# Graph aggregation with a residual and layer norm: a rebuilt last block of rows (768 of them projected from high and low parts, two products and the root at the end rearranged)

## The chip, the cores and the metric

The kernel runs on one core of a Trainium2 chip. The metric is the device time of one execution in microseconds (us); each kernel is run several times and the median is compared. The engines that matter are TensorE (PE in the rows; its weight loads are PEld), VectorE (DVE), ScalarE (ACT) and the DMA queues that SyncE (SPq) and ScalarE (ACTq) issue.

## What is computed

N is 4096 rows, C is 256 features, all in float32. adj is sparse in its values, but dense as an array.

```python
support = x @ weight                                  # [4096, 256] @ [256, 256]
gnn = (1.0 - t) * support + t * (adj @ support)       # adj [4096, 4096]
y = x + gnn
out = (y - mean(y)) / sqrt(var(y) + 1e-5)             # over the 256 features
```

The kernel uses that both products are linear: it first makes z = (1-t) x + t (adj @ x), transposed with features on the partitions, and then projects it, y = x + z @ weight.

## The kernel before

**Tiling.** The 4096 output rows are worked in four passes q = 0 to 3 of 1024 rows (eight tiles of 128 rows, r = 0 to 7). In a pass, the contraction over 4096 runs in 16 pieces k of two tiles each. A piece of adj is a load of 1 MB into one of three buffers adj_raw, as four blocks of 512 columns: A11 and A12 belong to the first half of the rows (r = 0 to 3), A21 and A22 to the second (r = 4 to 7). LAST is 13, so the last three pieces are k = 13, 14 and 15.

**Numbers in two parts.** TensorE multiplies a reduced float32 fast. So each operand is split into a high part (a copy into the reduced type, by ScalarE: `high`, L271 to L279) and a low part (the original less the high part, by VectorE: `low`, L420 and L425), and each product is three matmuls: high by high, low by high, high by low (`three`, L642). adj_hi and adj_lo have four slots; `used` counts the slots that TensorE has finished, `hi_made` and `lo_made` the parts made. The function `order` computes the count for each (q, k) that others wait for.

**Pieces with seven products.** In some pieces (SEVEN; in the last pass k = 3, 5, 7, 9, 11) seven products of combined blocks take the place of eight (`seven`). Part of them is gathered in the joint bank, `joint(q)`. After the last of these (k = 11), ScalarE copies one product (`keep_p1`, L311) and VectorE adds the products into z (`drain`, L462 to L476, ends with v_made). In the code both stand in the iteration k = 13.

**The end of a pass.** For q = 0 to 2 the projection of pass q lies inside the next pass: z is finished from the banks, split, and projected with three matmuls per product (`project`, L712). Row sums with x, statistics, variance, root, reciprocal, one Newton step (half_vr, half_vrr, rstd, shift) and normalization follow spread over the pieces, beside the next pass's matmuls.

**The last pass** has nothing to lie beside. There TensorE's program, written out by hand, is: pieces 13 to 15 for A11 and A12 (512 columns); the same for A21 and A22, first half of the columns (ROWS_A, that is r = 4 and 5); float32 products of rows 0 to 3 (`project_last`, L747, straight from z and w_raw, no parts); then A21 and A22 for ROWS_B (r = 6 and 7), by halves h of the features, with the float32 products of rows 4 and 5 and the first-half products of rows 6 and 7 put between; last the second-half products of rows 6 and 7. `last_place(r)` says which bank holds row tile r. VectorE finishes z in steps (`last_z`, L599) as `last_y_made` allows, adds x (L506, L623), takes statistics (L515), and makes variance (L520 to L530) and scale and shift (L536 to L547) for rows 0 to 3 and later for rows 4 to 7; ScalarE takes the roots (L316), normalizes rows 0 to 3, 5 and 7 (L319), and VectorE rows 4 and 6 (L605). Three stores leave: rows 0 to 3, 4 to 5, 6 to 7.

Each engine runs its own instructions strictly in the written order.

## Time and profile before

| | |
|---|---|
| median of three runs | 377.88 us (377.87 to 377.88) |
| profiled execution, device time | 377.67 us |
| its span in the profile | 375.9 us |
| TensorE busy (matmul) | 365.5 us, 97% |
| VectorE busy | 317.2 us, 84% |
| ScalarE busy | 201.7 us, 54% |
| granted TensorE clock, mean | 0.995 of full |

The span is the time from the first to the last instruction in the profile; the device time has another 1.8 us around it. A busy share is an average over the whole span and says little of the last 35 us, which are read by themselves in the rows below.

### The profile page before, as it was taken

To read this page: it belongs to the slowest core of one execution; us is meant where nothing else is said; L and a number is where in the kernel's file an instruction comes from. 1 tells how busy PE (TensorE), PEld (TensorE's weight loads), DVE (VectorE), ACT (ScalarE), POOL (GpSimd) and SP (SyncE) were. 2 spreads that over 40 slices of the span, in tenths; PEclk is the share of its full clock that TensorE was granted. 3 is DMA by queue.
4 is the path that set the end of the run, shared out by engine and by line. 5 is a ranking of instruction groups with operands and counts; after the bars stand their busy time and mean duration, and the time that the engine had idled before them with its cause. 6 is when DMAs were issued, how large, how long until landed. Compare 5 with 4: busy or idle time off the path is not lost.

```text
span 375.9 us, 4240 instructions
## 1 busy us (share of the span) xinstructions
PE 365.5 (97%) x1698; PEld 303.6 (81%) x1698; DVE 317.2 (84%) x354; ACT 201.7 (54%) x187; POOL 0.2 (0%) x4
## 2 busy tenths in 40 slices
PE   8999999999999999999999999999999999999991
PEld 4878888788898888888898888888889888887990
DVE  4978799999989988858999998985998998959274
ACT  4776567742636786544524587555162578634012
POOL 0000000000000000000000000000000000000000
PEclk9999999999999999999999999999999999999997
DMA  7999865668363785586535577659326468580002
GB/s 215 399 414 375 330 228 194 208 247 303 136 253 139 268 316 175 213 312 228 223 122 191 221 291 295 220 187 377 144 98 235 157 264 335 224 304 31 2 0 112
DMA packets 18867, 84.42 MB, mean 225 GB/s; under 512 B 2208, under 2 KB 2720, under 8 KB 10656
## 3 DMA queue, kind: packets, MB, share of 16 engines
q1 hardware_dynamic: 17696, 79.70, 57.8%
q10 hardware_dynamic: 1152, 4.46, 3.1%
q8 instruction: 13, 0.21, 0.2%
q14 instruction: 6, 0.05, 0.0%
HBM read 79.95 MB, written 4.19 MB: 224 GB/s over the span
## 4 chain that ended last, share of the span: by engine, by line
PE 89%; DVE 4%; DMA 3%; SPq 2%; ACT 1%; issue 0%; ACTq 0%; DVEq 0%
PE banks L642 83%; PE banks L712 5%; DMA adj_raw<-adj_cols 3%; PE banks L747 2%; SPq L222 2%; DVE adj_lo L420 1%; DVE z L462 1%; ACT adj_hi L271 1%; SPq L208 1%; ACT rows_x L319 0%; DVE rows_x L623 0%; DVE stats L515 0%; DVE adj_sum L471 0%; DVE adj_sum L466 0%; DVE adj_sum L476 0%
## 5 line engine op out<-in xcount | busy, mean ns | idle before, releaser
L420 DVE TENSOR_TENSOR adj_lo<-adj_raw,adj_hi 128x2048 fp32r<-128x2048 f32 x61 | 138.9, 2286 | 20.2 <-ACT adj_hi L271 15.3
L642 PE MATMUL banks<-adj_hi,x_hi 128*128 128x512 f32 (+1 forms) x400 | 153.9, 385 | 1.2 <-DVE adj_lo L420 1.0
L642 PE MATMUL banks<-adj_lo,x_hi 128*128 128x512 f32 (+1 forms) x400 | 153.1, 383 | 0.0
L642 PE MATMUL banks<-adj_hi,x_lo 128*128 128x512 f32 (+1 forms) x400 | 153.1, 383 | 0.0
L271 ACT ACTIVATE adj_hi<-adj_raw 128x2048 fp32r<-128x2048 f32 x41 | 78.2, 1914 | 47.5 <-PE banks L642 22.2
L642 PEld LDWEIGHTS banks<-adj_hi,x_hi 128*128 128x128 f32 x400 | 75.2, 188 | 17.1 <-issue 1.7
L642 PEld LDWEIGHTS banks<-adj_hi,x_lo 128*128 128x128 f32 x400 | 75.2, 188 | 14.7
L642 PEld LDWEIGHTS banks<-adj_lo,x_hi 128*128 128x128 f32 x400 | 75.2, 188 | 14.5
L273 ACT ACTIVATE adj_hi<-adj_raw 128x1024 fp32r<-128x1024 f32 x20 | 21.2, 1060 | 33.0 <-PE banks L642 31.7
L279 ACT ACTIVATE adj_hi<-adj_sum 128x1536 fp32r<-128x1536 f32 x20 | 29.8, 1489 | 15.7 <-PE banks L642 15.7
L425 DVE TENSOR_TENSOR adj_lo<-adj_sum,adj_hi 128x1536 fp32r<-128x1536 f32 x20 | 35.0, 1752 | 1.7 <-ACT adj_hi L279 1.7
L642 PE MATMUL banks<-adj_hi,f_hi 128*128 128x512 f32 x80 | 31.1, 389 | 0.0
L642 PE MATMUL banks<-adj_lo,f_hi 128*128 128x512 f32 x80 | 31.1, 389 | 0.0
L642 PE MATMUL banks<-adj_hi,f_lo 128*128 128x512 f32 x80 | 31.1, 389 | 0.0
L395 DVE TENSOR_TENSOR adj_sum<-adj_raw 128x1024 f32<-128x1024 f32 x20 | 24.4, 1221 | 6.6 <-DMA adj_raw<-adj_cols 6.5
L276 ACT ACTIVATE adj_hi<-adj_raw 128x1024 fp32r<-128x1024 f32 x20 | 21.0, 1048 | 5.3 <-DVE adj_raw L401 5.3
L319 ACT ACTIVATE rows_x<-rows_x,shift,rstd 128x256 f32<-128x256 f32 x30 | 15.6, 587 | 3.8 <-DVE shift L547 3.4
L642 PEld LDWEIGHTS banks<-adj_hi,f_hi 128*128 128x128 f32 x80 | 15.0, 188 | 3.1
L642 PEld LDWEIGHTS banks<-adj_hi,f_lo 128*128 128x128 f32 x80 | 15.0, 188 | 3.1
L642 PEld LDWEIGHTS banks<-adj_lo,f_hi 128*128 128x128 f32 x80 | 15.0, 188 | 3.1
L299 ACT ACTIVATE adj_hi<-z 128x1024 fp32r<-128x1024 f32 x6 | 6.4, 1062 | 20.2 <-DVE z L485 20.0
L398 DVE TENSOR_TENSOR adj_sum<-adj_sum,adj_raw 128x512 f32<-128x512 f32 x20 | 13.8, 692 | 0.7
(67 smaller groups left out, 276.5 us busy)
## 6 DMA issues: line engine op xcount, KB each, us to landing
adj_raw<-adj_cols SPq DMA_DIRECT2D x61, 1024.0 KB, 4.9
rows_x<-x_rows SPq DMA_DIRECT2D x31, 256.0 KB, 6.2
z<-x_cols SPq DMA_DIRECT2D x16, 256.0 KB, 5.2
adj_raw<-adj_cols SPq DMA_DIRECT2D x12, 256.0 KB, 6.7
out<-rows_x ACTq DMA_DIRECT2D x3, 1024.0 KB, 4.1
out<-rows_x ACTq DMA_DIRECT2D x1, 512.0 KB, 2.6
out<-rows_x ACTq DMA_DIRECT2D x2, 256.0 KB, 2.0
rows_x<-x_rows ACTq DMA_DIRECT2D x2, 128.0 KB, 4.7
```

The source lines that it names most:

```text
L222: sp.dma_start(adj_raw[:, k, b, :], adjt[0, k, :, b, :]).then_inc(head_landed[k][b], 16)
L271: nc.scalar.activation(adj_hi[:, s, :, :], adj_raw[:, n % RAW, :, :], ACT.Copy).then_inc(hi_made, 1)
L273: nc.scalar.activation(adj_hi[:, s, A11:A22 + 1, :], adj_raw[:, n % RAW, A11:A22 + 1, :], ACT.Copy).then_inc(hi_made, 1)
L276: nc.scalar.activation(adj_hi[:, s, A21:A12 + 1, :], adj_raw[:, n % RAW, A21:A12 + 1, :], ACT.Copy).then_inc(hi_made, 1)
L279: nc.scalar.activation(adj_hi[:, (s + 1) % SLOTS, 0:3, :], adj_sum[:, :, :], ACT.Copy).then_inc(hi_made, 1)
L319: nc.scalar.activation(rows_x[:, r, :], rows_x[:, r, :], ACT.Identity, bias=shift[:, r:r + 1], scale=rstd[:, r:r + 1]).then_inc(norm_made, 1)
L395: nc.vector.tensor_tensor(mixed[:, SA:SB + 1, :], raw[:, A21:A21 + 1, :].broadcast_to((P, 2, COLS)), raw[:, A11:A22 + 1, :], ALU.subtract) ...
L398: nc.vector.tensor_tensor(mixed[:, SC, :], mixed[:, SA, :], raw[:, A22, :], ALU.subtract).then_inc(sum_steps, 1)
L420: nc.vector.tensor_tensor(adj_lo[:, s, :, :], adj_raw[:, n % RAW, :, :], adj_hi[:, s, :, :].bitcast(F32), ALU.subtract).then_inc(lo_made, 1)
L425: nc.vector.tensor_tensor(adj_lo[:, s, 0:3, :], adj_sum[:, :, :], adj_hi[:, s, 0:3, :].bitcast(F32), ALU.subtract).then_inc(lo_made, 1)
L642: mm = nc.tensor.matmul(ps, wp, ap[:, s, b, cols], start=(first and i == 0), stop=(last and i == 2))
L712: mm = nc.tensor.matmul(direct(q)[:, r // 2, r % 2 * C:(r % 2 + 1) * C], zp[:, s, b, rows], wp[:, feats], start=(h == 0 and i == 0), stop= ...
```

## The change

Five edits, all in the last pass.

1. **Low parts of k = 14 and 15 in halves.** In place of `low`, `low_part` makes A11 and A12 (R1_BLOCKS) of k = 14 ahead of the drain, then behind the drain A11 and A12 of k = 15, then A21 and A22 (R2_BLOCKS) of each. ScalarE makes the high part of k = 14 ahead of keep_p1. TensorE's waits count accordingly.
2. **Rows 0 to 5 (768 rows) projected from parts.** z of the first half of rows, and of ROWS_A, is split into a free slot (Z_SLOT) by ScalarE and VectorE; TensorE projects six row tiles in one run of 36 matmuls, ahead of all ROWS_B accumulation.
3. **First-half products of rows 6 and 7** move from between the ROWS_B matmuls to behind them.
4. **Rows 0 to 5 share** one variance, one scale and shift, and one store; VectorE normalizes rows 4 and 5.
5. **Rows 6 and 7** get mean and variance from an aggregation instruction (bn_aggr); ScalarE takes the root of a quarter of variance plus eps, with a pointer as bias; two correction steps and one reciprocal give 1/std, and the normalization subtracts the mean and multiplies.

```diff
+            elif q == PAIRS - 1 and k > LAST:
+                n_slot, n_hi, n_lo = n_slot + 1, n_hi + 1, n_lo + 2
...
+Z_SLOT = (SLOT[PAIRS - 1, PIECES - 1] + 1) % SLOTS
...
-                    high(q, k)
+                    if q < PAIRS - 1 or k != LAST + 1:
+                        high(q, k)
+                    if q == PAIRS - 1 and k == LAST:
+                        high(q, LAST + 1)
...
-            root(PAIRS - 1, slice(0, HALF))
+            act.wait_ge(used, SLOT[PAIRS - 1, LAST - 1] + 1)
+            act.wait_ge(last_z_made, 1)
+            nc.scalar.activation(adj_hi[:, Z_SLOT, 0:2, :], z[:, 0:2, :], ACT.Copy).then_inc(hi_made, 1)
+            act.wait_ge(last_z_made, 2)
+            nc.scalar.activation(adj_hi[:, Z_SLOT, 2:4, ROWS_A], z[:, 2:4, ROWS_A], ACT.Copy).then_inc(hi_made, 1)
+            row = (PAIRS - 1) * ROW_TILES
+            root(PAIRS - 1, slice(0, 6))
             act.wait_ge(shift_made, PAIRS)
-            for r in range(HALF):
+            for r in range(4):
                 normalize(r)
-            act.wait_ge(norm_made, (PAIRS - 1) * ROW_TILES + 4)
-            row = (PAIRS - 1) * ROW_TILES
-            act.dma_start(out_v[:, row * C:(row + 4) * C],
-                          rows_x[:, 0:4, :].rearrange("p r f -> p (r f)")).then_inc(last_stored[0], 16)
-            root(PAIRS, slice(HALF, ROW_TILES))
-            act.wait_ge(shift_made, PAIRS + 1)
-            for n in range(1, 3):
-                rows = slice(2 + 2 * n, 4 + 2 * n)
-                normalize(rows.stop - 1)
-                act.wait_ge(norm_made, (PAIRS - 1) * ROW_TILES + 4 + n)
-                act.wait_ge(last_norm_made, n)
-                act.dma_start(out_v[:, (row + rows.start) * C:(row + rows.stop) * C],
-                              rows_x[:, rows, :].rearrange("p r f -> p (r f)")).then_inc(last_stored[n], 16)
+            act.wait_ge(norm_made, row + 4)
+            act.wait_ge(last_norm_made, 2)
+            act.dma_start(out_v[:, row * C:(row + 6) * C],
+                          rows_x[:, 0:6, :].rearrange("p r f -> p (r f)")).then_inc(last_stored[0], 16)
+            act.wait_ge(quarter_eps_made, 1)
+            act.wait_ge(last_moments_made, 2)
+            nc.scalar.activation(last_half_std[:, :], last_moments[:, :, 1], ACT.Sqrt, bias=quarter_eps[:, 0:1],
+                                 scale=0.25).then_inc(last_half_std_made, 1)
+            act.wait_ge(last_norm_made, 4)
+            act.dma_start(out_v[:, (row + 6) * C:(row + 8) * C],
+                          rows_x[:, 6:8, :].rearrange("p r f -> p (r f)")).then_inc(last_stored[1], 16)
             act.wait_ge(stored, (PAIRS - 1) * 16)
-            for n in range(3):
+            for n in range(2):
...
+            def low_part(k, blocks):
+                n, s = (PAIRS - 1) * PIECES + k, SLOT[PAIRS - 1, k] % SLOTS
+                dve.wait_ge(hi_made, HI[PAIRS - 1, k])
+                nc.vector.tensor_tensor(adj_lo[:, s, blocks, :], adj_raw[:, n % RAW, blocks, :],
+                                        adj_hi[:, s, blocks, :].bitcast(F32), ALU.subtract).then_inc(lo_made, 1)
...
+            nc.vector.memset(quarter_eps[:, :], 0.25 * EPS).then_inc(quarter_eps_made, 1)
...
-                    low(q, k)
+                    if q < PAIRS - 1 or k <= LAST:
+                        low(q, k)
+                    if q == PAIRS - 1 and k == LAST:
+                        low_part(LAST + 1, R1_BLOCKS)
+                    if q == PAIRS - 1 and k == LAST + 1:
+                        low_part(LAST + 2, R1_BLOCKS)
+                        low_part(LAST + 1, R2_BLOCKS)
+                    if q == PAIRS - 1 and k == LAST + 2:
+                        low_part(LAST + 2, R2_BLOCKS)
...
             dve.wait_ge(v_made, PAIRS)
             last_z(direct(q)[:, 0:2, :], slice(0, 2), ALL_ROWS, 1).then_inc(last_z_made, 1)
+            dve.wait_ge(hi_made, HI[q, PIECES - 1] + 1)
+            nc.vector.tensor_tensor(adj_lo[:, Z_SLOT, 0:2, :], z[:, 0:2, :], adj_hi[:, Z_SLOT, 0:2, :].bitcast(F32),
+                                    ALU.subtract).then_inc(lo_made, 1)
             last_z(direct(q)[:, 2:4, :], slice(2, 4), ROWS_A, 2).then_inc(last_z_made, 1)
             last_z(direct(q)[:, 2:4, :], slice(2, 4), ROWS_B, 2).then_inc(part_made, 1)
+            dve.wait_ge(hi_made, HI[q, PIECES - 1] + 2)
+            nc.vector.tensor_tensor(adj_lo[:, Z_SLOT, 2:4, ROWS_A], z[:, 2:4, ROWS_A],
+                                    adj_hi[:, Z_SLOT, 2:4, ROWS_A].bitcast(F32), ALU.subtract).then_inc(lo_made, 1)
             sums(q, (0, 1))
             statistics(q, slice(0, 4))
-            variance(q, q, slice(0, 4))
             sums(q, (2,))
+            statistics(q, slice(4, 6))
+            variance(q, q, slice(0, 6))
             dve.wait_ge(part_made, 1)
             last_z(joint(q)[:, 0:1, :], slice(2, 3), ROWS_B, 3).then_inc(last_z_made, 1)
-            scale_and_shift(q, slice(0, 4))
-            statistics(q, slice(4, 6))
+            scale_and_shift(q, slice(0, 6))
             last_z(joint(q)[:, 1:2, :], slice(3, 4), ROWS_B, 4).then_inc(last_z_made, 1)
+            dve.wait_ge(shift_made, PAIRS)
+            last_norm(4, rstd[:, 4:5], shift[:, 4:5], ALU.mult, ALU.add)
+            last_norm(5, rstd[:, 5:6], shift[:, 5:6], ALU.mult, ALU.add)
             for r in (6, 7):
                 dve.wait_ge(projected, (PAIRS - 1) * (BLOCKS - 1) + 3 + r - 5)
                 nc.vector.tensor_tensor(rows_x[:, r, :], last_place(r), rows_x[:, r, :], ALU.add).then_inc(sum_made, 1)
             dve.wait_ge(sum_made, PAIRS * BLOCKS + 1)
             statistics(q, slice(6, 8))
-            variance(q, q + 1, slice(4, 8))
-            scale_and_shift(q + 1, slice(4, 8))
-            dve.wait_ge(shift_made, PAIRS + 1)
-            last_norm(4)
-            last_norm(6)
+            for i in range(2):
+                dve.wait_ge(stats_made, q * ROW_TILES + 7 + i)
+                nc.vector.bn_aggr(last_moments[:, i, :], stats[:, 6 + i, :]).then_inc(last_moments_made, 1)
+            dve.wait_ge(last_moments_made, 2)
+            nc.vector.tensor_scalar(last_quarter[:, :], last_moments[:, :, 1], 0.25, 0.25 * EPS, ALU.mult,
+                                    ALU.add).then_inc(last_quarter_made, 1)
+            dve.wait_ge(last_half_std_made, 1)
+            nc.vector.reciprocal(last_rough[:, :], last_half_std[:, :]).then_inc(last_rough_made, 1)
+            dve.wait_ge(last_quarter_made, 1)
+            dve.wait_ge(last_rough_made, 1)
+            for i in range(2):
+                nc.vector.scalar_tensor_tensor(out=last_std[:, i:i + 1], in0=last_quarter[:, i:i + 1],
+                                               scalar=last_rough[:, i:i + 1], in1=last_half_std[:, i:i + 1],
+                                               op0=ALU.mult, op1=ALU.add).then_inc(last_std_made, 1)
+            dve.wait_ge(last_std_made, 2)
+            nc.vector.reciprocal(last_rstd[:, :], last_std[:, :]).then_inc(last_rstd_made, 1)
+            dve.wait_ge(last_rstd_made, 1)
+            for i in range(2):
+                last_norm(6 + i, last_moments[:, i, 0:1], last_rstd[:, i:i + 1], ALU.subtract, ALU.mult)
...
             for k in last:
-                pe.wait_ge(lo_made, LO[q, k])
+                pe.wait_ge(lo_made, LO[q, LAST] + k - LAST)
                 mm = plain(q, k, (A11, A12))
             mm.then_inc(last_y_made, 1)
             for k in last:
+                pe.wait_ge(lo_made, LO[q, PIECES - 1] - (PIECES - 1 - k))
                 mm = plain(q, k, (A21, A22), ROWS_A)
             mm.then_inc(last_y_made, 1)
-            for r in range(4):
-                mm = project_last(r, range(HALVES), 1)
+            pe.wait_ge(v_made, PAIRS)
+            for r in range(6):
+                pe.wait_ge(lo_made, LO[q, PIECES - 1] + 1 + r // 4)
+                rows = slice(r % 4 * P, (r % 4 + 1) * P)
+                for h in range(HALVES):
+                    feats, b = slice(h * C, (h + 1) * C), r // 4 * 2 + h
+                    for i, (zp, wp) in enumerate([(adj_hi, w_hi), (adj_hi, w_lo), (adj_lo, w_hi)]):
+                        mm = nc.tensor.matmul(last_place(r), zp[:, Z_SLOT, b, rows], wp[:, feats],
+                                              start=(h == 0 and i == 0), stop=(h == HALVES - 1 and i == 2))
                 if r % 2 == 1:
                     mm.then_inc(projected, 1)
-            pe.wait_ge(v_made, PAIRS)
             for h in range(HALVES):
                 for k in last:
                     mm = plain(q, k, (A21, A22), ROWS_B, joint(q), (h,))
-                    if k == LAST + 1:
-                        if h == 0:
-                            project_last(4, range(HALVES), 2)
-                            project_last(5, range(HALVES), 2).then_inc(projected, 1)
-                        else:
-                            pe.wait_ge(part_made, 1)
-                            project_last(6, (0,), 3)
-                            project_last(7, (0,), 3)
                 mm.then_inc(last_y_made, 1)
+            pe.wait_ge(part_made, 1)
+            project_last(6, (0,), 3)
+            project_last(7, (0,), 3)
             project_last(6, (1,), 4).then_inc(projected, 1)
             project_last(7, (1,), 4).then_inc(projected, 1)
 
```

The order of VectorE's program around the drain (adj_sum and z there are the drain's, adj_lo the low parts), before:

```order
L420 TENSOR_TENSOR adj_lo<-adj_raw,adj_hi 128x2048 [waits hi_made] x2
L466 TENSOR_TENSOR adj_sum<-adj_sum,banks 128x512 [waits p1_kept,xt_scaled,used]
L462 SCALAR_TENSOR_TENSOR z<-banks,t_col,z 128x512
L469 TENSOR_TENSOR adj_sum<-adj_sum,banks 128x512 [waits v_steps]
L471 TENSOR_TENSOR adj_sum<-adj_sum,banks 128x512 [waits v_steps]
L462 SCALAR_TENSOR_TENSOR z<-adj_sum,t_col,z 128x512
L462 SCALAR_TENSOR_TENSOR z<-adj_sum,t_col,z 128x512 [waits v_steps]
L476 TENSOR_TENSOR adj_sum<-adj_sum,banks 128x512 [waits v_steps]
L462 SCALAR_TENSOR_TENSOR z<-adj_sum,t_col,z 128x512 [waits v_steps]
L420 TENSOR_TENSOR adj_lo<-adj_raw,adj_hi 128x2048 [waits hi_made] x2
```

and now:

```order
L451 TENSOR_TENSOR adj_lo<-adj_raw,adj_hi 128x2048 [waits hi_made] x2
L432 TENSOR_TENSOR adj_lo<-adj_raw,adj_hi 128x2x512 [waits hi_made]
L497 TENSOR_TENSOR adj_sum<-adj_sum,banks 128x512 [waits p1_kept,xt_scaled,used]
L493 SCALAR_TENSOR_TENSOR z<-banks,t_col,z 128x512
L500 TENSOR_TENSOR adj_sum<-adj_sum,banks 128x512 [waits v_steps]
L502 TENSOR_TENSOR adj_sum<-adj_sum,banks 128x512 [waits v_steps]
L493 SCALAR_TENSOR_TENSOR z<-adj_sum,t_col,z 128x512
L493 SCALAR_TENSOR_TENSOR z<-adj_sum,t_col,z 128x512 [waits v_steps]
L507 TENSOR_TENSOR adj_sum<-adj_sum,banks 128x512 [waits v_steps]
L493 SCALAR_TENSOR_TENSOR z<-adj_sum,t_col,z 128x512 [waits v_steps]
L432 TENSOR_TENSOR adj_lo<-adj_raw,adj_hi 128x2x512 [waits hi_made]
L432 TENSOR_TENSOR adj_lo<-adj_raw,adj_hi 128x1024 [waits hi_made] x2
```

One half of k = 14's low part now stands ahead of the drain, and the three other halves behind it.

On TensorE, the place where the first-half products of rows 6 and 7 stood (w_raw by z), before:

```order
L642 MATMUL banks<-adj_lo,x_hi 128x256
L642 MATMUL banks<-adj_hi,x_lo 128x256
L747 MATMUL banks<-w_raw,z 128x256 [waits last_z_made,part_made]
L747 MATMUL banks<-w_raw,z 128x256 [waits last_z_made]
L642 MATMUL banks<-adj_hi,x_hi 128x256
L642 MATMUL banks<-adj_lo,x_hi 128x256
```

and the end of its program now:

```order
L705 MATMUL banks<-adj_hi,x_hi 128x256
L705 MATMUL banks<-adj_lo,x_hi 128x256
L705 MATMUL banks<-adj_hi,x_lo 128x256
L810 MATMUL banks<-w_raw,z 128x256 [waits last_z_made,part_made]
L810 MATMUL banks<-w_raw,z 128x256 [waits last_z_made] x3
```

Accumulation followed these products before; now all four stand behind the last accumulation, and nothing follows.

VectorE's last instructions, from the variance of rows 4 to 7 on, before:

```order
L520 TENSOR_TENSOR mean_sum<-stats 128x4 [waits stats_made]
L522 TENSOR_TENSOR mean_diff<-stats 128x4
L524 SCALAR_TENSOR_TENSOR squares<-stats 128x4
L527 SCALAR_TENSOR_TENSOR between<-mean_diff 128x4 [waits moments_made]
L530 SCALAR_TENSOR_TENSOR var_eps<-squares,between 128x4 [waits between_made]
L536 RECIPROCAL rough<-std 128x4 [waits std_made]
L538 SCALAR_TENSOR_TENSOR half_vr<-var_eps,rough 128x4 [waits rough_made]
L541 TENSOR_TENSOR half_vrr<-half_vr,rough 128x4 [waits half_vr_made]
L544 SCALAR_TENSOR_TENSOR rstd<-half_vrr,rough 128x4 [waits half_vrr_made]
L547 SCALAR_TENSOR_TENSOR shift<-mean_sum,rstd 128x4 [waits rstd_made]
L605 TENSOR_SCALAR rows_x<-rows_x,rstd,shift 128x256 [waits shift_made]
L605 TENSOR_SCALAR rows_x<-rows_x,rstd,shift 128x256
```

and now, from the normalization of row 5 on:

```order
L645 TENSOR_SCALAR rows_x<-rows_x,rstd,shift 128x256
L672 TENSOR_TENSOR rows_x<-banks,rows_x 128x256 [waits projected] x2
L546 BN_STATS stats<-rows_x 128x6 [waits sum_made]
L546 BN_STATS stats<-rows_x 128x6
L677 BN_AGGR last_moments<-stats 128x2 [waits stats_made] x2
L679 TENSOR_SCALAR last_quarter<-last_moments 128x2 [waits last_moments_made]
L682 RECIPROCAL last_rough<-last_half_std 128x2 [waits last_half_std_made]
L686 SCALAR_TENSOR_TENSOR last_std<-last_quarter,last_rough,last_half_std 128x1 [waits last_rough_made,last_quarter_made]
L686 SCALAR_TENSOR_TENSOR last_std<-last_quarter,last_rough,last_half_std 128x1
L690 RECIPROCAL last_rstd<-last_std 128x2 [waits last_std_made]
L645 TENSOR_SCALAR rows_x<-rows_x,last_moments,last_rstd 128x256 [waits last_rstd_made]
L645 TENSOR_SCALAR rows_x<-rows_x,last_moments,last_rstd 128x256
```

Five instructions stood between the statistics and the root, and five between the root and the normalization; now two stand ahead of the root and four behind it, with one (last_quarter) beside it.

## Rows read from the trace of the kernel before

**Rows 1.** The page, part 4: shares of the chain, by engine.
```profile
PE 89%; DVE 4%; DMA 3%; SPq 2%; ACT 1%; issue 0%; ACTq 0%; DVEq 0%
```
**Rows 2.** Timeline of TensorE; start us, us, engine, line, op, out<-in, count, [idle before].
```profile
343.24 0.39 PE L642 MATMUL banks<-adj_hi,x_hi 128*128 128x512 f32 x1
...
345.74 0.39 PE L642 MATMUL banks<-adj_hi,x_lo 128*128 128x512 f32 x1
346.36 0.50 PE L642 MATMUL banks<-adj_hi,x_hi 128*128 128x512 f32 x1 [0.24 <-DVE adj_lo L420]
```
**Rows 3.** Timeline of TensorE, from the first 256-column matmul on.
```profile
351.96 0.28 PE L642 MATMUL banks<-adj_hi,x_hi 128*128 128x256 f32 x1
...
356.27 3.62 PE L747 MATMUL banks<-w_raw,z 128*128 128x256 f32 x16
...
361.16 1.89 PE L747 MATMUL banks<-w_raw,z 128*128 128x256 f32 x8
...
366.50 0.28 PE L642 MATMUL banks<-adj_hi,x_lo 128*128 128x256 f32 x1
367.35 1.13 PE L747 MATMUL banks<-w_raw,z 128*128 128x256 f32 x4 [0.58 <-DVE z L599]
```
**Rows 4.** Timeline of VectorE, behind the last accumulation.
```profile
366.81 0.48 DVE L599 SCALAR_TENSOR_TENSOR z<-banks,t_col,z 128x256 f32<-128x256 f32 x1 [0.92 <-PE banks L642]
368.09 0.85 DVE L623 TENSOR_TENSOR rows_x<-banks,rows_x 128x256 f32<-128x256 f32 x2 [0.79 <-PE banks L747]
368.98 0.75 DVE L515 BATCH_NORM_STATS2 stats<-rows_x 128x6 f32<-128x256 f32 x2
...
370.74 0.18 DVE L536 RECIPROCAL rough<-std 128x4 f32<-128x4 f32 x1 [0.27 <-ACT std L316]
370.95 0.16 DVE L538 SCALAR_TENSOR_TENSOR half_vr<-var_eps,rough 128x4 f32<-128x4 f32 x1
...
371.74 0.73 DVE L605 TENSOR_SCALAR rows_x<-rows_x,rstd,shift 128x256 f32<-128x256 f32 x2
```
**Rows 5.** Timeline of ScalarE and its queue, the last root and store.
```profile
370.50 0.20 ACT L316 ACTIVATE std<-var_eps 128x4 f32<-128x4 f32 x1 [3.16 <-DVE var_eps L530]
...
373.38 0.34 ACTq L377 DMA_DIRECT2D out<-rows_x  x1
```
**Rows 6.** Timeline of VectorE, around the drain and the first z.
```profile
327.35 1.75 DVE L425 TENSOR_TENSOR adj_lo<-adj_sum,adj_hi 128x1536 fp32r<-128x1536 f32 x1
...
338.73 0.69 DVE L466 TENSOR_TENSOR adj_sum<-adj_sum,banks 128x512 f32<-128x512 f32 x1 [1.19 <-ACT adj_sum L311]
...
344.02 4.49 DVE L420 TENSOR_TENSOR adj_lo<-adj_raw,adj_hi 128x2048 fp32r<-128x2048 f32 x2
352.23 1.28 DVE L599 SCALAR_TENSOR_TENSOR z<-banks,t_col,z 128x1024 f32<-128x1024 f32 x1 [3.72 <-PE banks L642]
```
**Rows 7.** Timeline of ScalarE: the high part of k = 13, then keep_p1.
```profile
333.30 1.92 ACT L271 ACTIVATE adj_hi<-adj_raw 128x2048 fp32r<-128x2048 f32 x1 [3.52 <-PE banks L642]
338.00 0.60 ACT L311 ACTIVATE adj_sum<-banks 128x512 f32<-128x512 f32 x1 [2.78 <-PE banks L642]
```
**Rows 8.** The page, part 6: DMA issues, count, KB each, us to landing.
```profile
adj_raw<-adj_cols SPq DMA_DIRECT2D x61, 1024.0 KB, 4.9
...
out<-rows_x ACTq DMA_DIRECT2D x1, 512.0 KB, 2.6
```
**Rows 9.** Groups by line and shape, whole span: count, busy us, mean ns, idle before.
```profile
L319 ACT ACTIVATE rows_x<-rows_x,shift,rstd 128x256 f32<-128x256 f32 x30 | 15.6, 587 | 3.8 <-DVE shift L547 3.4 <-DVE rows_x L605 0.4
...
L506 DVE TENSOR_TENSOR rows_x<-banks,rows_x 128x512 f32<-128x512 f32 x15 | 9.8, 685 | 3.9 <-PE banks L712 2.0 <-PE banks L747 1.8
...
L493 DVE TENSOR_TENSOR adj_lo<-z,adj_hi 128x1024 fp32r<-128x1024 f32 x6 | 7.1, 1221 | 0.0
L299 ACT ACTIVATE adj_hi<-z 128x1024 fp32r<-128x1024 f32 x6 | 6.4, 1062 | 20.2 <-DVE z L485 20.0
...
L263 ACT ACTIVATE x_hi<-rows_x 128x256 fp32r<-128x256 f32 x1 | 0.4, 417 | 0.6 <-DMA rows_x<-x_rows 0.6
```
**Rows 10.** Busy time by stretch: us, PE, PEld, DVE, ACT, POOL, PEclk, DMA share, GB/s.
```profile
352.00:356.00 4.00, 4.00 (x35) 4.00 (x34) 1.28 (x1) 0.00 (x0) 0.00 (x0) 1.00 0.02 4
```

23 lines of the change are left out of this document (19 added, 4 removed).

## Prediction

> **What bounds the kernel now.** I read the chain that ended last first: TensorE holds 89% of the span [rows 1]. For the first 340 us the change edits nothing that TensorE waits for, so the question is the last 35 us, and I read those in the order of time, first TensorE, then VectorE and ScalarE. The reader is to see four things there.
>
> First, one stop. The matmuls of 512 columns start every 0.227 us (345.74 less 343.24, over 11), but the first of k=14 starts 0.62 us after the one before it, for adj_lo (L420), and the next ones are slow to get going [rows 2]. Second, TensorE then runs without a pause to the last accumulation, which starts at 366.50. In that stretch an accumulation of 256 columns takes 0.12 us (36 between 351.96 and 356.27), and a float32 product is two records of 0.216 us (16 records end 3.62 us after their first start, 8 records 1.89 us; 1.73 over 8) [rows 3]. Third, behind the last accumulation stands a serial piece: z L599 at 366.81, the last products at 367.35, the addition to row 6 at 368.09 [rows 3, 4]. Fourth, everything behind that is a chain of short steps, and none of it is TensorE: statistics, variance, root, reciprocal and correction, normalization, stores [rows 4, 5]. Each microsecond taken off either piece is a microsecond of the time, because nothing runs beside them that is longer.
>
> **The low parts in halves.** Before, VectorE drains the joint bank (338.73 to 344.1), then makes the low parts of k=14 and k=15, 4.49 us for the two [rows 6]; k=14 is done at about 346.3, where TensorE wants it at 345.74+0.227=345.97. After, the half of k=14 that comes first (A11, A12) is made ahead of the drain. It needs ScalarE's high part, now moved ahead of keep_p1, and that waits for the first product group of k=11. Nine matmuls of that piece stand between this release and the keep_p1 at 338.00, so it comes at 338.00-9x0.227=335.96; ScalarE is free at 333.30+1.92=335.22 [rows 7], and the load of this piece, which waits for the low part that ended at 327.35+1.75=329.1, takes 4.9 us [rows 6, 8]. High part to 337.88, half a low part of 1.22 us (the row of 1024 elements) [rows 9] to 339.14. Queued behind it on VectorE is the drain: it starts 0.41 us later than 338.73, and ends near 344.5. Behind keep_p1 on ScalarE is the high part of k=15, which stays in place since keep_p1's own release is 338.00. Who waits for the drain? The half of k=15 (done 345.7, wanted 348.7) and v_made (wanted after 355). So the delay costs nothing and the stop goes: 346.36-345.97=0.39. The slow restart goes too: 24 matmuls from 346.36 to 351.96 took 5.60, and 24x0.227 is 5.45, another 0.15 [rows 2]. **Term A: 0.54.** The second halves are ready by 348, wanted from 351.4. Next late thing on this path: none until the projection.
>
> **Rows 0 to 5 from high and low parts.** Removed: 12 float32 products, 24 records x 0.216 = 5.18 us. Added: 36 products of 256 columns x 0.12 = 4.32 us. **Term B: 0.86.** The entry and exit of a float32 group show as one odd start, but by their ends the groups cost just 0.216 a record, so I take nothing extra. The Trainium skill (FP8 and Floating Point Precision, TensorE Precision Notes) says that a true FP32 product makes four passes through the array and a reduced one a single pass; estimated with four passes at the 0.12 us of the short matmul here, the removed work would be 5.76 and the term 1.44, that is a time of 373.5. The two records of 0.216 disagree by that tenth, since they are the product itself.
>
> What must be ready: z of the first half starts 0.27 after TensorE's switch (352.23 against 351.96), so at 351.68, 1.28 us [rows 3, 6]; ScalarE's high part of 1024 elements 1.06, VectorE's low part 1.22 [rows 9]: ready at 355.3. TensorE arrives at 351.41+4.31=355.7. Cover 0.4 us, less the time by which weights are loaded ahead of their matmul. Rows 4 and 5 need the second pair: z to 357.4 in two steps, the low part to 358.05; TensorE arrives at 355.7+24x0.12=358.6. Cover 0.5 us. Both waits are priced at nothing; without their cover the overrun goes straight into the time.
>
> **The first-half products of rows 6 and 7 behind the accumulation.** Four records, 0.86 us, leave the path ahead of the last accumulation and fill the time in which z L599 works. Before, from the end of the last accumulation (366.50+0.28) to the addition of row 6 (368.09) took 1.31 [rows 3, 4]. After, the same stretch is six records, 6x0.216=1.30, while z needs only 0.03+0.48+0.06=0.57. So the whole moved piece is gained: **term C: 0.86.** The addition to row 6 comes at 368.09-2.26=365.83.
>
> **VectorE's new load, laid under TensorE.** I add it up, with 0.69 per sum of two rows (successive ones overlap by 0.08) [rows 9], 0.35 per statistic, 0.77 for the variance, 0.48 per z, 1.0 for root to shift, 0.73 for two normalizations [rows 4, 5]: sums 358.0 to 359.5, four statistics to 360.8, third sum to 361.4, two statistics to 362.1, variance to 362.8, z of block 2 to 363.3 (its data ended at 362.4), shift at 364.2, z of block 3 at 364.56 when its data end (0.4 spare), normalizations of rows 4 and 5 to 365.7 (0.13 spare against 365.83). Priced at nothing; the spare is thin, which is the first rival. The memset of quarter_eps lies in the first wait for x and costs nothing. The slower store (six rows, issued near 366.3) starts 3 us before the last; the store of 512 KB landed in 2.6 us, so 768 KB should be down by then.
>
> **Root straight from the variance.** Before: from the end of the statistics (368.98+0.75=369.73) to the root at 370.50, 0.77 us, five instructions. After: two aggregations, one of them behind the last statistic. No row shows an aggregation. Lower bound 0.15, the other tiny instructions; upper bound 0.41, a full statistic over 256 elements [rows 4]. I take 0.20, near the tiny ones since it reads six elements: 0.03+0.20+0.03=0.26. **Term D: 0.51**, or 0.30 at the upper bound. The root now has a pointer as bias: Identity with two pointers averages 0.587, Copy without one 0.417 [rows 9], 0.085 for each, so 0 to 0.09; the root's row doesn't tell whether its constant bias already is such a pointer, and I take the loss. **Term E: -0.09.** From the reciprocal to the first normalization: 371.74-370.74=1.00 now. After: reciprocal 0.20, two corrections 0.08+0.20 plus 0.06 for a pointer (z 0.48 against an addition's 0.42 [rows 4]), reciprocal 0.20, in all 0.74. last_quarter is made during the root. **Term F: 0.26.**
>
> **The last stores.** Before, normalization starts at 371.74 and the last store is issued at 373.38, 1.64 later: ScalarE normalizes row 5, issues, normalizes row 7, issues. After, VectorE normalizes two rows (0.73) and ScalarE issues 0.03 later: 0.76. **Term G: 0.88.** The tail from that issue to the span's end stays (375.9-373.38=2.52) [rows 5, 8].
>
> **Sum.** 0.54+0.86+0.86+0.51-0.09+0.26+0.88=3.82. The profiled execution took 377.67 (span 375.9), so 373.85; it lies 0.21 under the median of the runs, 377.88, so I forecast 374.06, say **374.1** for the median (1.0% faster).
>
> **Rivals.** (1) VectorE becomes the bound behind row 5: the chain z, high, low, sums, statistics, variance, normalizations overruns TensorE. For it: spares of 0.13 to 0.5 us only, and six handovers between engines added. Against: every duration has a row. An overrun of about 0.7 gives 374.8. (2) The closing chain gives little: an aggregation of 0.41 twice in a row, slower pointer reads, a store delayed by the larger one: 0.6 lost, 374.7. (3) The change doesn't do what it says about the early stop: the load or the high part of k=14 is late, or the drain's delay comes back; term A is nil, 374.6. Against: 6 us between issue and use. (4) Slower than before. The new stretch is some 15 us of short matmuls with nothing between them, 351.4 to 366.3. The granted clock is 1.00, the level of 2.4 GHz, between 352 and 356 in just such work [rows 10]. Should it be granted only 1.2 GHz there, each microsecond at that level does half its work, and all 15 of it at that level would give 389; the change is slower than before from 3.8 such microseconds on. Nothing in the rows speaks for it.
>
> **How the numbers follow.** Forecast 0.65, rival 1 0.14, rival 2 0.12, rival 3 0.07, rival 4 0.02. The range takes in the forecast with the bounds of its unknown terms (D to 0.30; B up to 1.44; the store's tail by 0.3 either way) and reaches to rivals 1 to 3: 373.4 to 375.0. A measurement of this kernel can tell about 0.2% (0.76 us) from no change: all but rival 4 are faster by more, so faster 0.97, same 0.01, slower 0.02.
>
> **What would show it.** Right: no idle time of TensorE near 346; 36 products from adj_hi and adj_lo at 0.12 with no wait ahead of row 0 or row 4; row 6's addition near 365.8; last store issued near 369.6; span near 372.1. Wrong: TensorE waiting for adj_lo from z (rival 1), z L599's successor or row 6's addition held by VectorE rather than TensorE (rival 1), aggregations over 0.3 or a root of 0.3 (rival 2), a remaining wait near 346 (rival 3), matmuls of 0.24 us (rival 4).

## The result, and the profile after

| kernel | median us | lowest to highest | span of the profiled execution |
|---|---|---|---|
| before | 377.88 | 377.68 to 379.48 (6 runs) | 375.9 |
| changed | 374.0 | 373.79 to 375.61 (6 runs) | 372.3 |

The ratio is 0.990, with a 95% interval of 0.9882 to 0.9918: the changed kernel is about 1.0% faster, and its slowest run lies below the fastest of before. The forecast was 374.1, with a range of 373.4 to 375.0. The profiled execution took 374.08, 3.59 less than the profiled one of before (377.67).

Both profiled executions begin keep_p1 of the last pass at the same time (338.00 [rows 7] and 338.01), so their last 35 us can be laid side by side directly. First the timeline of TensorE in the changed kernel; the columns are start, us, engine, line, operation, out<-in, count.

```profile
345.75 0.39 PE L705 MATMUL banks<-adj_hi,x_lo 128*128 128x512 f32 x1
345.97 0.39 PE L705 MATMUL banks<-adj_hi,x_hi 128*128 128x512 f32 x1
...
351.41 0.28 PE L705 MATMUL banks<-adj_hi,x_hi 128*128 128x256 f32 x1
...
355.73 0.28 PE L829 MATMUL banks<-w_hi,adj_hi 128*128 128x256 f32 x1
...
360.05 0.28 PE L705 MATMUL banks<-adj_hi,x_hi 128*128 128x256 f32 x1
...
364.25 0.28 PE L705 MATMUL banks<-adj_hi,x_lo 128*128 128x256 f32 x1
364.37 1.89 PE L810 MATMUL banks<-w_raw,z 128*128 128x256 f32 x8
```

The first two rows answer to [rows 2]: the first matmul of k=14 starts 0.22 us behind its predecessor, where it was 0.62. The switch to 256 columns comes at 351.41, which was 351.96 [rows 3]. From there 36 accumulations, 36 projections and 36 accumulations take 4.32 us each, without a gap, and all eight records of the four float32 products stand in one row: TensorE no longer stops for z.

VectorE behind the last accumulation (it answers to [rows 4]):

```profile
364.57 0.48 DVE L639 SCALAR_TENSOR_TENSOR z<-banks,t_col,z 128x256 f32<-128x256 f32 x1 [0.31 <-PE banks L705]
364.97 0.73 DVE L645 TENSOR_SCALAR rows_x<-rows_x,rstd,shift 128x256 f32<-128x256 f32 x2
365.86 0.86 DVE L672 TENSOR_TENSOR rows_x<-banks,rows_x 128x256 f32<-128x256 f32 x2 [0.17 <-PE banks L810]
366.76 0.75 DVE L546 BATCH_NORM_STATS2 stats<-rows_x 128x6 f32<-128x256 f32 x2
367.43 0.30 DVE L677 BATCH_NORM_AGGREGATE last_moments<-stats 128x2 f32<-128x6 f32 x2
367.76 0.17 DVE L679 TENSOR_SCALAR last_quarter<-last_moments 128x2 f32<-128x2 f32 x1
368.15 0.17 DVE L682 RECIPROCAL last_rough<-last_half_std 128x2 f32<-128x2 f32 x1 [0.22 <-ACT last_half_std L399]
368.43 0.35 DVE L686 SCALAR_TENSOR_TENSOR last_std<-last_quarter,last_rough,last_half_std 128x1 f32<-128x1 f32 x2
368.81 0.17 DVE L690 RECIPROCAL last_rstd<-last_std 128x2 f32<-128x2 f32 x1
369.01 0.73 DVE L645 TENSOR_SCALAR rows_x<-rows_x,last_moments,last_rstd 128x256 f32<-128x256 f32 x2
```

And ScalarE with its queue (it answers to [rows 5]):

```profile
366.40 0.34 ACTq L395 DMA_DIRECT2D out<-rows_x  x1
367.82 0.29 ACT L399 ACTIVATE last_half_std<-last_moments,quarter_eps 128x2 f32<-128x2 f32 x1 [1.45 <-DVE last_moments L677]
369.78 0.34 ACTq L402 DMA_DIRECT2D out<-rows_x  x1
```

The addition to row 6 comes at 365.86, 2.23 earlier than before. The last store is issued at 369.78, 3.60 earlier than 373.38. The span ends 2.52 behind that issue, as before.

### The profile page after: what moved, and what is told of

Same layout as the page of the kernel before. It is cut to its first block, busy times and chain, and to the rows that moved or that the text cites. A ratio compares the mean times of both kernels' runs of the same rounds, so it can differ in the third digit from the quotient of the medians.

```text
span 372.3 us, 4269 instructions
## 1 busy us (share of the span) xinstructions
PE 364.2 (98%) x1710; PEld 303.5 (82%) x1710; DVE 319.3 (86%) x358; ACT 202.6 (54%) x187; POOL 0.2 (0%) x4
## 4 chain that ended last, share of the span: by engine, by line
PE 92%; DMA 3%; SPq 2%; DVE 1%; ACT 1%; issue 0%; DVEq 0%; ACTq 0%
PE banks L705 86%; PE banks L775 5%; DMA adj_raw<-adj_cols 3%; SPq L240 2%; PE banks L829 1%; DVE adj_lo L451 1%; SPq L226 1%; ACT adj_hi L289 1%; PE banks L810 0%; DVE rows_x L672 0%; DVE stats L546 0%; DVE rows_x L645 0%; DVE last_std L686 0%; DVEq L99 0%; ACT last_half_std L399 0%
## 5 line engine op out<-in xcount | busy, mean ns | idle before, releaser
L451 DVE TENSOR_TENSOR adj_lo<-adj_raw,adj_hi 128x2048 fp32r<-128x2048 f32 x59 | 134.4, 2286 | 20.9 <-ACT adj_hi L289 15.2
L337 ACT ACTIVATE rows_x<-rows_x,shift,rstd 128x256 f32<-128x256 f32 x28 | 14.4, 587 | 1.1 <-DVE shift L578 1.1
L426 DVE TENSOR_TENSOR adj_raw<-adj_raw,adj_sum 128x512 f32<-128x512 f32 x20 | 13.8, 692 | 0.7
```

What stands on the lines that cost most here:

```text
L337: nc.scalar.activation(rows_x[:, r, :], rows_x[:, r, :], ACT.Identity, bias=shift[:, r:r + 1], scale=rstd[:, r:r + 1]).then_inc(norm_made, 1)
L426: nc.vector.tensor_tensor(raw[:, A21, :], raw[:, A12, :], mixed[:, SC, :], ALU.add).then_inc(sums_made, 1)
L451: nc.vector.tensor_tensor(adj_lo[:, s, :, :], adj_raw[:, n % RAW, :, :], adj_hi[:, s, :, :].bitcast(F32), ALU.subtract).then_inc(lo_made, 1)
```

## How the experiments are read

Executions of one kernel differ by more than some terms of the sum: those of the changed kernel lie between 373.79 and 375.61. The traces show differences far ahead of the edit. In the row below, from the changed kernel, TensorE waits 0.90 near 23 us; in the kernel with the old closing chain (second fence) there are a longer stop there and another near 73 us.

```profile
23.64 0.47 PE L705 MATMUL banks<-adj_hi,x_hi 128*128 128x512 f32 x1 [0.90 <-DVE adj_lo L451]
```

```profile
23.86 0.47 PE L688 MATMUL banks<-adj_hi,x_hi 128*128 128x512 f32 x1 [1.61 <-DVE adj_lo L448]
...
73.33 0.47 PE L688 MATMUL banks<-adj_hi,x_hi 128*128 128x512 f32 x1 [1.03 <-DVE adj_lo L448]
```

So keep_p1 of the last pass begins anywhere from 337.12 to 339.87 in these profiles. Behind it no load of adj is waited for, and the last 35 us repeat: the distance from keep_p1 to the issue of the last store is 31.77 in both profiles of the changed kernel, and 31.54, 31.53 and 31.53 in three kernels with the same chain. Each experiment is therefore read by this distance (and by that to the span's end, which is rounded to 0.1), from one profiled execution each. keep_p1 is released by TensorE's last product group of k=11, which no experiment touches: in all fourteen profiles it starts 0.42 to 0.43 behind the start of that group's last matmul, also where the high part of k=14 now stands ahead of it. The medians stand beside it, and say less.

| kernel | median | keep_p1 | last issue | distance | to the span's end |
|---|---|---|---|---|---|
| before | 377.88 | 338.00 | 373.38 | 35.38 | 37.90 |
| changed | 374.0 | 338.01 | 369.78 | 31.77 | 34.29 |
| changed, again | 374.04 | 337.95 | 369.72 | 31.77 | 34.25 |
| low parts whole | 375.45 | 337.52 | 369.86 | 32.34 | 34.88 |
| first-half products between | 375.01 | 338.80 | 371.41 | 32.61 | 35.10 |
| rows 0 to 5 in float32 | 374.93 | 337.90 | 370.52 | 32.62 | 35.10 |
| old closing chain | 374.89 | 339.87 | 372.12 | 32.25 | 34.73 |
| old closing chain and stores | 375.38 | 337.93 | 371.09 | 33.16 | 35.67 |
| VectorE plus 0.61 | 374.04 | 339.05 | 371.00 | 31.95 | 34.45 |
| VectorE plus 1.14 | 374.85 | 338.25 | 370.74 | 32.49 | 34.95 |
| last store split | 374.81 | 337.12 | 368.94 (second of two) | 31.82 | 34.18 |
| shorter chain | 374.83 | 339.31 | 370.85 | 31.54 | 34.09 |
| shorter chain, two queues | 374.69 | 338.87 | 370.40 | 31.53 | 33.83 |
| the same with the memset | 373.36 | 338.31 | 369.84 | 31.53 | 33.79 |

## Experiments

**The changed kernel again.**

> The changed kernel once more, on the chip of the next two. Read by the distance from keep_p1 of the last pass to the last store's issue, since the time ahead of it differs by over a microsecond between executions: 31.77, and 34.29 to the span's end, as in its first trace. By the medians 374.0 plus or minus 1.

Median 374.04 (373.65 to 374.54, 4 runs), distance 31.77: the same to a hundredth. This is what makes differences of 0.1 in the distance readable.

**Term A undone: the low parts whole.**

```diff
-                    if q < PAIRS - 1 or k != LAST + 1:
-                        high(q, k)
-                    if q == PAIRS - 1 and k == LAST:
-                        high(q, LAST + 1)
+                    high(q, k)
...
-                    if q < PAIRS - 1 or k <= LAST:
-                        low(q, k)
...
+                    low(q, k)
```

> The changed kernel with the low parts of k=14 and k=15 made whole again and the high part of k=14 behind keep_p1 (term A undone, the rest kept). Theory (the stop and the slow restart near 346 lie on the path, nothing later absorbs them): 0.54 us more than the changed kernel's 374.0, so 374.55, TensorE idle again for about 0.24 behind adj_lo near 346, every later step 0.54 later. Rival (a later wait, of TensorE for z's low part or of VectorE, absorbs part of it): 374.0 to 374.2, the addition to row 6 still near 365.9.

The stop is back, in the timeline of TensorE:

```profile
345.25 0.39 PE L692 MATMUL banks<-adj_hi,x_lo 128*128 128x512 f32 x1
345.88 0.50 PE L692 MATMUL banks<-adj_hi,x_hi 128*128 128x512 f32 x1 [0.24 <-DVE adj_lo L446]
```

The distance is 32.34, 0.57 more, against 0.54 forecast; nothing behind it absorbs a part. The median (375.45) rose by more, but its four runs reach from 374.17 to 375.81; the profiled one, 374.17, had keep_p1 0.49 earlier than the changed kernel.

**Term C undone: the first-half products between.**

```diff
                 for k in last:
                     mm = plain(q, k, (A21, A22), ROWS_B, joint(q), (h,))
+                    if k == LAST + 1 and h == 1:
+                        pe.wait_ge(part_made, 1)
+                        project_last(6, (0,), 3)
+                        project_last(7, (0,), 3)
                 mm.then_inc(last_y_made, 1)
-            pe.wait_ge(part_made, 1)
-            project_last(6, (0,), 3)
-            project_last(7, (0,), 3)
```

> The changed kernel with the first-half products of rows 6 and 7 put back between the last two pieces of the last accumulation (term C undone). Theory (behind the accumulation they fill the time in which z is made): 0.85 us more, 374.85, with TensorE idle about 0.6 behind the last z again. Rival (the 0.86 comes from moving them out of an interrupted accumulation, not from the cover): no idle time of TensorE behind z and 374.2 or less.

```profile
364.43 1.03 PE L810 MATMUL banks<-w_raw,z 128*128 128x256 f32 x4
366.75 1.13 PE L810 MATMUL banks<-w_raw,z 128*128 128x256 f32 x4 [0.58 <-DVE z L639]
```

TensorE's 0.58 of idle time behind z is back, the same as in [rows 3], and the distance is 32.61: 0.84 more, against 0.86. The gain is the cover.

**Term B undone: rows 0 to 5 in float32.**

```diff
             for r in range(6):
-                pe.wait_ge(lo_made, LO[q, PIECES - 1] + 1 + r // 4)
...
+                mm = project_last(r, range(HALVES), 1 + r // 4)
```

and the splitting of z on ScalarE and VectorE is left out.

> The changed kernel with rows 0 to 5 as 12 float32 products in one run, straight from z, without the splitting of z on ScalarE and VectorE (term B undone). Theory (24 records of 0.216 against 36 of 0.12, TensorE bounds both): 0.86 more, 374.85. Rival (the price of float32 lay in the switching between kinds, three times before and once here): 374.3. Rival 2 (VectorE's splitting already held the path): less than 374.3 too, but with the addition to row 6 no later than 366.2.

```profile
355.62 5.35 PE L799 MATMUL banks<-w_raw,z 128*128 128x256 f32 x24
360.61 0.47 PE L694 MATMUL banks<-adj_hi,x_hi 128*128 128x256 f32 x1
```

The 24 records end 5.35 behind their first start, which with 0.38 for the last one is 0.216 each. The distance is 32.62: 0.85 more, against 0.86. Both rivals fall. Ahead of the last float32 products there is one run of them here where the kernel before had three, and the price per record is the same, so it isn't in the switching; and VectorE, with less to do, doesn't bring the end forward. A float32 product of 256 columns costs 0.432 here, and three reduced ones 0.36. The four passes of the Trainium skill (FP8 and Floating Point Precision, TensorE Precision Notes), taken at 0.12 each, give an estimate of 0.48 a product, which would have made the term 1.44; the trace has a tenth less for the product, and the measurement decides.

**Terms D, E and F undone: the old closing chain.** For rows 6 and 7 `variance`, `root` and `scale_and_shift` as before, each over two columns:

```diff
-                nc.vector.bn_aggr(last_moments[:, i, :], stats[:, 6 + i, :]).then_inc(last_moments_made, 1)
...
+            variance(q, q + 1, slice(6, 8))
+            scale_and_shift(q + 1, slice(6, 8))
+            dve.wait_ge(shift_made, PAIRS + 1)
```

> The changed kernel with the old variance (three moments, between, var_eps), root without a pointer bias, and the old scale and shift for rows 6 and 7 (terms D, E, F undone; stores as in the change). Theory by the terms on record: 0.51-0.09+0.26=0.68 more, 374.7; by the trace of the changed kernel, where the root comes 0.31 behind the statistics and the reciprocal to the normalization takes 0.86, 0.46-0.09+0.14=0.51 more, 374.5. Rival (the short instructions cost the same by number of dependent steps): 0.2 or less, 374.2.

```profile
369.40 0.16 DVE L548 TENSOR_TENSOR mean_sum<-stats 128x2 f32<-128x2 f32 x1
...
369.93 0.16 DVE L558 SCALAR_TENSOR_TENSOR var_eps<-squares,between 128x2 f32<-128x2 f32 x1
370.36 0.17 DVE L564 RECIPROCAL rough<-std 128x2 f32<-128x2 f32 x1 [0.27 <-ACT std L334]
...
371.35 0.73 DVE L642 TENSOR_SCALAR rows_x<-rows_x,rstd,shift 128x256 f32<-128x256 f32 x2
```

The distance is 32.25, 0.48 more. That is the trace's 0.51 and not the forecast's 0.68. The reciprocal to the normalization takes 0.99 in the old form (370.36 to 371.35) and 0.86 in the new one (368.15 to 369.01), so the new arithmetic saves 0.13 there, where 0.26 was forecast.

**Terms D to G undone: the old closing chain and stores.** Besides, rows 4 and 5 are normalized late, and three stores leave, ScalarE normalizing rows 5 and 7 between them, as in the code of before.

> As the kernel with the old closing chain, and besides rows 4 and 5 are normalized late and the three old stores return (VectorE normalizes rows 4 and 6, ScalarE rows 5 and 7 between two stores): terms D to G undone. Theory (term G is worth 0.88, since ScalarE's two normalizations and a store's issue stand in a row): 0.88 more than the kernel with the old closing chain alone, about 375.4. Rival (the end is set by the landing of the data, and the larger, earlier store doesn't help): less than 0.3 more.

```profile
369.44 0.60 ACT L337 ACTIVATE rows_x<-rows_x,shift,rstd 128x256 f32<-128x256 f32 x1 [1.03 <-DVE shift L579]
370.07 0.34 ACTq L403 DMA_DIRECT2D out<-rows_x  x1
370.46 0.60 ACT L337 ACTIVATE rows_x<-rows_x,shift,rstd 128x256 f32<-128x256 f32 x1 [0.42 <-DVE rows_x L646]
371.09 0.34 ACTq L403 DMA_DIRECT2D out<-rows_x  x1
```

33.16 against 32.25: 0.91 for term G (0.88 forecast). The four steps stand in a row on one engine, and the median moved by 0.49 only, within what the head of the execution adds or takes. In the end of the span the two kernels differ by 0.94, so the landing hides nothing of it.

**How much VectorE spares: 0.61 and 1.14 more.** One addition that computes nothing of use, ahead of the last z:

```diff
+            nc.vector.tensor_tensor(adj_raw[:, 1, 0:1, :], adj_raw[:, 2, 0:1, :], adj_raw[:, 2, 0:1, :], ALU.add)
             last_z(joint(q)[:, 1:2, :], slice(3, 4), ROWS_B, 4).then_inc(last_z_made, 1)
```

(the second with two blocks of 512 columns in place of one).

> The changed kernel with one addition over 512 columns (0.61 us, into a buffer that nobody reads any more) on VectorE ahead of the last z. VectorE spares 0.31 there and 0.17 ahead of row 6's addition in the trace. Theory (TensorE bounds, spares as read): z comes 0.21 later, row 6's addition 0.05 to 0.1 later, 374.1. Rival (VectorE is already the bound): 0.6 more, 374.6.

> The same with an addition over 1024 columns (1.14 us). Theory: the last z comes 0.75 later, TensorE waits for it by 0.6, row 6's addition 0.65 later, 374.65: behind the spare every further 0.1 us of VectorE costs 0.1. Rival (VectorE is already the bound): 1.14 more, 375.1.

TensorE's weight loads (PEld) with 0.61 more:

```profile
365.29 0.74 PEld L811 LDWEIGHTS banks<-w_raw,z 128*128 128x128 f32 x4
366.34 0.73 PEld L811 LDWEIGHTS banks<-w_raw,z 128*128 128x128 f32 x4 [0.32 <-DVE z L639]
```

The distances are 31.95 and 32.49, 0.18 and 0.72 more: behind the spare, the 0.54 by which the second addition is longer cost 0.54. VectorE isn't the bound (the first rival of the prediction), but there is hardly any spare either. The addition made z only 0.20 later, since VectorE had waited for the data of z (0.31 of idle time in the changed kernel); of these 0.20 all but 0.02 came through, where 0.05 to 0.1 was expected. The reason lies in the weight loads: the products take z as their weights, and in these rows a load starts with the matmul before it. In the changed kernel the fifth of the eight loads is the first that needs the last z:

```profile
365.02 0.59 PE L810 MATMUL banks<-w_raw,z 128*128 128x256 f32 x2
365.11 0.19 PEld L810 LDWEIGHTS banks<-w_raw,z 128*128 128x128 f32 x1
```

The first row holds the fourth and the fifth record, so the fifth load was due at 365.02. It started at 365.11, behind the end of z (364.57+0.48=365.05), and so it already waited a little; the fifth record still started in time, at 365.02+0.59-0.38=365.23. The prediction saw z ready 0.29 before the four covering records end. 0.16 of that was never there: it counted the four records from the end of the last accumulation (364.53, so to 365.39), but the first of them starts 0.12 behind the start of that accumulation. Nearly all of the other 0.13 is the weight load. What is left as spare is the 0.02 that didn't come through.

**The last store split.**

```diff
-            act.wait_ge(last_norm_made, 4)
-            act.dma_start(out_v[:, (row + 6) * C:(row + 8) * C],
-                          rows_x[:, 6:8, :].rearrange("p r f -> p (r f)")).then_inc(last_stored[1], 16)
+            for n in range(1, 3):
+                act.wait_ge(last_norm_made, 2 + n)
+                act.dma_start(out_v[:, (row + 5 + n) * C:(row + 6 + n) * C], rows_x[:, 5 + n, :]).then_inc(last_stored[n], 16)
```

> The changed kernel with the last store of rows 6 and 7 (256 KB) split in two of 128 KB, row 6 issued as soon as it is normalized. The last issue stays at the same time. By the landings of 2.0 us for 256 KB, 2.6 for 512 and 3.3 for 768, 128 KB should land in about 1.7: theory (the landing grows with the size): 0.2 to 0.3 less, 373.8. Rival (the tail is a fixed time of a transfer): no change, 374.0, or slightly more when the second issue waits for the first.

```profile
368.56 0.34 ACTq L403 DMA_DIRECT2D out<-rows_x  x1
368.94 0.45 ACTq L403 DMA_DIRECT2D out<-rows_x  x1
```

The end behind keep_p1 is 34.18 against 34.29 and 34.25, 0.1 less, which is no more than the span's end is rounded to: between theory and rival. 128 KB landed in 1.8, 256 KB in 2.0, so the smaller store does land sooner. But the second issue starts at 368.94, 0.05 later than a single store would have been issued (337.12+31.77=368.89), and takes 0.45 where an issue by itself takes 0.34. That the queue takes back a part of the 0.2 by these two is the likely reading, and the run with two queues below tests it. (The expectation of that run puts the second issue 0.48 behind the first; the rows show 0.38.)

**A shorter chain, and the last row on another queue.** The root takes an immediate bias of zero (eps then enters in the correction alone, through last_quarter), and one semaphore serves last_quarter and last_rough:

```diff
-            act.wait_ge(quarter_eps_made, 1)
             act.wait_ge(last_moments_made, 2)
-            nc.scalar.activation(last_half_std[:, :], last_moments[:, :, 1], ACT.Sqrt, bias=quarter_eps[:, 0:1],
+            nc.scalar.activation(last_half_std[:, :], last_moments[:, :, 1], ACT.Sqrt,
                                  scale=0.25).then_inc(last_half_std_made, 1)
...
-            dve.wait_ge(last_quarter_made, 1)
-            dve.wait_ge(last_rough_made, 1)
+            dve.wait_ge(last_rough_made, 2)
```

> The changed kernel with the root's bias an immediate zero (the root is then of a quarter of the variance, and the correction with a quarter of variance plus eps brings eps in), and one semaphore for the rough reciprocal and last_quarter. Theory (the 0.09 of the pointer bias, the wait that ScalarE's queue takes ahead of the root, and the second wait of VectorE ahead of last_std lie on the path): root 0.20 instead of 0.29, 0.06 less ahead of the root, 0.06 less ahead of last_std, together 0.2: 31.56 from keep_p1 to the last issue. Rival (the root's length isn't the pointer's): 31.65 or more.

```profile
369.06 0.20 ACT L395 ACTIVATE last_half_std<-last_moments 128x2 f32<-128x2 f32 x1 [1.39 <-DVE last_moments L672]
```

```profile
368.73 0.30 DVE L672 BATCH_NORM_AGGREGATE last_moments<-stats 128x2 f32<-128x6 f32 x2
369.06 0.17 DVE L674 TENSOR_SCALAR last_quarter<-last_moments 128x2 f32<-128x2 f32 x1
369.29 0.17 DVE L677 RECIPROCAL last_rough<-last_half_std 128x2 f32<-128x2 f32 x1
369.49 0.35 DVE L680 SCALAR_TENSOR_TENSOR last_std<-last_quarter,last_rough,last_half_std 128x1 f32<-128x1 f32 x2
```

The distance is 31.54, 0.23 less, against 0.2 expected: the root takes 0.20 instead of 0.29; it starts 0.33 behind the start of the aggregations instead of 0.39; and reciprocal to last_std is 0.20 instead of 0.28. The run changes the three together; the rows tell them apart. Then the second queue: row 7's store comes from SyncE.

```diff
+            sp.wait_ge(last_norm_made, 4)
+            sp.dma_start(out_v[:, (row + 7) * C:(row + 8) * C], rows_x[:, 7, :]).then_inc(last_stored[2], 16)
...
-            act.wait_ge(last_norm_made, 4)
-            act.dma_start(out_v[:, (row + 6) * C:(row + 8) * C],
-                          rows_x[:, 6:8, :].rearrange("p r f -> p (r f)")).then_inc(last_stored[1], 16)
+            act.wait_ge(last_norm_made, 3)
+            act.dma_start(out_v[:, (row + 6) * C:(row + 7) * C], rows_x[:, 6, :]).then_inc(last_stored[1], 16)
```

> The same, and the last store split: row 6 from ScalarE's queue as soon as it is normalized, row 7 from SyncE's, which is idle. In the kernel with both stores on ScalarE's queue the second issue came 0.48 behind the first, some 0.15 later than one store of both would have been issued, and 128 KB landed in 1.8 us against 2.0. Theory (the smaller store lands sooner, and the free queue issues at once): the last issue as in the kernel before, the span's end 0.2 earlier against it: 33.9 from keep_p1. Rival (SyncE's queue issues later than ScalarE's, or the two stores share the engines): 34.1.

```profile
370.40 0.35 SPq L268 DMA_DIRECT2D out<-rows_x  x1
```

It is issued 0.76 behind the start of the normalizations (369.64), the same as for one store of both, so the free queue adds nothing, and the end is at 33.83: 0.26 less than the chain alone and 0.46 less than the changed kernel. Yet the medians of these two, 374.83 and 374.69, lay above the 374.04 of the changed kernel measured beside them; in the profiled executions keep_p1 began later, at 339.31 and 338.87. One difference to the changed kernel lies at the start: both lack the memset of quarter_eps. The last run put it back.

> The kernel with the shorter chain and the last store on two queues, with the memset of quarter_eps put back as VectorE's second instruction (nothing reads it). The two kernels without it began keep_p1 of the last pass at 338.87 and 339.31, the changed kernel at 338.01 and 337.95, and their medians are 0.6 to 0.8 above it though their ends behind keep_p1 are 0.2 and 0.4 us shorter. Theory (when keep_p1 comes is set by the loads of the first pieces, and differs between executions and programs whatever VectorE's second instruction is): the end behind keep_p1 is 33.83 again, and the medians lie anywhere in 373.5 to 375. Rival (the memset's absence delayed the head): keep_p1 near 338.0 in all runs and a median of 373.6.

The end is 33.79, and this time the median is 373.36 (373.1 to 373.9, 5 runs), ratio 0.9875 with an interval of 0.9857 to 0.9892. It is the fastest version found by the median, and its slowest run is below the lowest of the kernel without the memset (374.11), though that one was measured on another chip. Its median is just outside what the theory allowed, and nearer to the rival. But the profile of it has keep_p1 at 338.31, not 338.0, with a stop of 1.01 near 23 us and one of 0.50 near 72 us. And three kernels that have the memset began keep_p1 at 338.80 (first-half products between), 339.05 (VectorE plus 0.61) and 339.87 (old closing chain), each with a second stop of about 1.04 near 72 or 73 us, so its absence isn't needed for a late head. Whether the program, the chip or the execution sets these early stops stays open. The end behind keep_p1 doesn't hang on it.

## Why the prediction was right, and where it missed

| term | forecast | trace | undone |
|---|---|---|---|
| A, stop and restart near 346 | 0.54 | 0.55 (351.96 to 351.41) | 0.57 |
| B, rows 0 to 5 from parts | 0.86 | | 0.85 |
| C, first-half products as cover | 0.86 | | 0.84 |
| A, B and C, addition to row 6 | 2.26 | 2.23 | |
| D, statistics to root | 0.51 | 0.46 | |
| E, the root itself | -0.09 | -0.09 | |
| F, reciprocal to normalization | 0.26 | 0.14 | |
| D, E and F | 0.68 | 0.51 | 0.48 |
| G, the last stores | 0.88 | 0.87 | 0.91 |
| sum | 3.82 | 3.60 | 3.65 |

The trace's values are differences between [rows 4, 5] and the fences above: the root came 0.77 behind the end of the statistics and now comes 0.31 behind (367.82 less 366.76+0.75); root to reciprocal was 0.24 and is 0.33; reciprocal to normalization was 1.00 and is 0.86. The undone terms add up to 0.57+0.85+0.84+0.48+0.91=3.65, and the distance itself fell from 35.38 to 31.77, 3.61 (in the table the last issue alone, 3.60). So the terms are independent of each other to within a few hundredths.

What bounds the kernel was read rightly: behind 346 us TensorE without a pause, then one serial chain. The stop near 346 went, and the drain's delay (VectorE began it at 339.13 instead of 338.73) cost nothing. The cover of z was the gain of the moved products.

The step that missed is **term F** of "Root straight from the variance": forecast 0.26, 0.14 in the traces. From the reciprocal to the normalization the forecast was 0.20+0.34+0.20=0.74, and the rows have 0.28+0.38+0.20=0.86. Of the miss of 0.12, 0.08 is a handover that was left out: last_std waits for two semaphores, and starts 0.28 behind the reciprocal. With one semaphore it starts 0.20 behind it. The other 0.04 is the pair of corrections (368.43 to 368.81): the 0.06 of a pointer was counted once, and both corrections have one, 0.216 each where the old ones took 0.16. **Term D** was short by 0.05 for the same kind of reason as the handover: ScalarE's queue has a wait of its own for quarter_eps between the aggregations and the root. The root starts 0.09 behind the end of the aggregations (367.43+0.30=367.73), and 0.03 behind it where that wait is gone (369.03 to 369.06). An aggregation itself takes 0.173 on average, near the 0.20 taken and far from the upper bound of 0.41. The root took 0.29, as term E has it; so "a root of 0.3", which the prediction names as a sign of rival 2, couldn't tell that rival from the forecast.

Two more points. The spare of z was put at 0.29 and was 0.02, since the covering records start earlier than counted and z is loaded as weights ahead of its matmul; I had seen the second for the projection, and not for the last products. It cost nothing here. And the agreement of the median to 0.1 is in part luck: the sum came out 0.22 above the trace's 3.60, but the profiled execution (374.08) lies 0.08 above its kernel's median, where that of before lay 0.21 below.

The rivals: VectorE as the bound is excluded, but only by some 0.02 us of spare for z; the closing chain gave less than forecast by 0.17, not by 0.6; the early stop is gone; the granted clock stays at 1.00, the level of 2.4 GHz, in the stretch of short matmuls, as this row of the changed kernel shows (us, busy time and count of PE, PEld, DVE, ACT, POOL, then the clock, the DMA share and GB/s):

```profile
352.00:364.00 12.00, 12.00 (x102) 12.00 (x101) 9.85 (x24) 1.90 (x3) 0.00 (x0) 1.00 0.00 0
```

## What to carry to other kernels

Where a kernel ends in a serial piece, look for independent work in front of it that can be moved behind its first step: two products (four records) moved behind the last accumulation gained 0.84 of their 0.86 us, because they fill the time in which their successor's operand is made. Price a chain of tiny instructions by its start-to-start times and count its waits one by one: here a second wait took 0.06 (ScalarE) and 0.08 us (VectorE) ahead of the instruction though it had been satisfied before. When executions differ by a microsecond somewhere else, compare the distance from a common event, and use the median for the verdict only.
